# Equality matrices of a table look-up built from sources copied into PSUM, and looked-up blocks in the first sweep too, in a four-layer graph network

## The chip, the cores and the metric

One NeuronCore of a Trainium2 chip runs the whole kernel. The metric is the device time of one execution in microseconds (us); lower is better. TensorE (PE) multiplies and transposes, VectorE (DVE) and ScalarE (ACT) work element by element, GpSimd (POOL) issues the indirect gathers, SyncE (SP) issues loads. They meet through semaphores alone.

## The reference, cut to what matters

A graph has 3125 nodes of 64 features and 103125 edges `src -> dst`, sorted by `dst`. Four layers follow one another, each with a layer norm before it and a residual after it:

```
edge_index = jnp.stack([src, dst])
h = jnp.maximum(_layernorm(x, axis=-1), 0.0)
x = x + _L0_gnn_ref(h, edge_index, ...)        # twice: x + segment_sum(x[src], dst)
...
x = x + _L1_gnn_ref(h, ..., edge_type_4)       # twice: normed sum of H[etype, src]
...
x = x + _L2_gnn_ref(h, ..., edge_type_8, ...)  # attention, softmax over the edges of a dst
...
x = x + _L3_gnn_ref(h, ...)                    # segment_max over the edges of a dst
```

Layer 0 is what the change is about. It aggregates twice, and each time takes `x[src]`, a row of 64 numbers of a table of 3125 rows, for every edge, and sums the rows of each run of equal `dst`.

## The kernel before, in words

**Blocks and sweeps.** Edges are cut into blocks of 512. A sweep is a pass over all of them. The two sweeps of layer 0 and the two of layer 1 are made by `sweep_pairs`, which works on 101 pairs of blocks: block b of the first half of the edges in partitions 0 to 63, and block b of the second half in partitions 64 to 127. Below, "block" means such a pair. The first sweep unrolls a turn of 6 blocks (`per`), the others a turn of 12; `all_blocks` writes the turn into a hardware loop and puts the side work (`side`) between turns.

**One fetched block.** GpSimd issues 8 indirect gathers (line 985) of 128 rows each into one of `per` slots of `G`. Block u may be gathered once block u - `per` has been turned. TensorE turns the block with 4 transposes into the bank `ps[u % 2]` (line 1017). VectorE scans it along the 512 edges with the flags `hold` (line 1081), which restarts the sum at each new `dst`. TensorE turns the result back with 4 transposes (line 1026), ScalarE copies it out of PSUM (line 1097) and stores it. SP loads the flags, six blocks ahead, and the indices.

**One looked-up block.** In the second sweep, every fourth block (`LOOK = 4`, blocks 3, 7, ...: 25 of 101) has no gathers. The table stays in SBUF, split into three bf16 pieces whose sum is the f32 row (`split`, `pieces`). For each of the 25 columns of nodes k, VectorE makes a matrix of zeros and ones, "edge e has node k of partition p as its source", and TensorE multiplies it by the pieces and adds up: 5 chunks of 5 columns, 3 pieces, 2 halves, 150 matmuls of 512 columns (line 1000). The matrix of a chunk comes from two instructions, one a half, each over 5 x 512 elements (line 1055): the source numbers, a broadcast int16 row in SBUF, are compared with `node_grid`, an int16 tile in SBUF that holds node k of partition p 512 times over. ScalarE fills `node_grid` ahead of the second sweep (line 1108). Three chunk buffers (`OHR`) lie in `PA` and `PB`.

**The order.** On VectorE, `body(u)` makes chunks for the coming look-up (one per block for the first three blocks of a group, two before the scan of the looked-up block itself) and then scans block u. On TensorE, `body(u)` turns or looks up block u + 1, waits for scan u, and turns u back. A look-up thus stands in front of the back-turn of the block before it. `onehot_up` tells TensorE that a chunk is made; `looked` tells VectorE that a chunk was used.

**Side work of the first sweep** (`first_side`), all between turns on VectorE: before turn 2 it makes the index tables and counts rows (`count_rows`), before 6 `find_ends`, before 8 `index_runs` and `piece_flags`, before 10 `count_kinds`, before 12 `spread_counts`, before 15 `norms`. GpSimd gathers 25 times more at turn 4 (`gather_rows`, line 350), ScalarE starts zero fills of `spread_d`.

**After the first sweep** GpSimd gathers each node's last row, and TensorE, ScalarE and VectorE compute the first half of layer 0 in a chain of small steps, before the second sweep can begin.

Of the kernel before, what the change touches and what calls it, by code (L numbers as in the profile page):

```python
# [60 lines left out]
LOOK = 4  # L61
# [19 lines left out]
def build(nc, A, out):  # L81
    with ExitStack() as ctx:
# [52 lines left out]
        EX = sb("EX", [128, 3, CPB, RW])  # L135
# [11 lines left out]
        cap = sb("cap", [D, FLAGS, BLK], BF16)  # L147
        held = sb("held", [RW, 2, BLK])
        prod = sb("prod", [RW, 2, BLK])
        act_sb = sb("act_sb", [D, 2, BLK])  # L150
# [48 lines left out]
        def scan_pieces(v, dst, flag, flag_min, val, op0, op1, rest, back):  # L199
# [13 lines left out]
            L.step(v, v.tensor_copy(srow[:, 0, 0:PQ], ps[2][0:1, 0:PQ]))  # L213
            L.step(v, v.tensor_copy(srow[:, 1, 0:PQ], ps[2][0:1, PQ:2 * PQ]))
# [9 lines left out]
            L.step(v, v.tensor_copy(scol[:, 2:3], ps[3][0:PQ, 0:1]))  # L224
            L.step(v, v.tensor_tensor_scan(dst[:, w], flag[:, w], val[:, w], scol[:, 2:3], op0, op1))

        def carry_pe(pe, c, back):

            pe.wait_ge(carry_req, c)
            pe.matmul(ps[2][0:1, 0:PQ], scol[:, 0:1], ident[0:PQ, 0:PQ], start=True, stop=True)  # L230
            pe.matmul(ps[2][0:1, PQ:2 * PQ], scol[:, 1:2], ident[0:PQ, 0:PQ], start=True, stop=True).then_inc(carry_row, 1)
            pe.wait_ge(carry_back, c)

            init = srow[:, 2, 1:PQ + 1] if back else srow[:, 2, 0:PQ]
            pe.matmul(ps[3][0:PQ, 0:1], init, ones[0:1, 0:1], start=True, stop=True).then_inc(carry_col, 1)
# [28 lines left out]
        nat_srcs = PC[:, 3200:3200 + HEADS].bitcast(I32)  # L264
        src16 = gn128.rearrange("p k f -> p (k f)")[:, 0:HEADS // 2].bitcast(I16)
# [14 lines left out]
        def load_types(sp):  # L280
            for dst, src in ((em3(srcs), em(A["src_it"])), (em3(pair_srcs), em(A["src_pair"])), (em3(t4s), em(A["t4_pair"])),
                             (em3(t8s), em(A["t8_it"])),
                             (nat_srcs, A["src_nat"].rearrange("(p f) -> p f", p=128)),
# [33 lines left out]
        def count_rows(v):  # L317

            L = dve_line
            v.wait_ge(types_in, 96)  # L320
            L.step(v, v.tensor_copy(src16, nat_srcs))
# [6 lines left out]
            L.step(v, v.tensor_copy(node_no[:, :], nid_i))  # L328
# [11 lines left out]
        def store_indices(sp):  # L340
# [3 lines left out]
            sp.dma_start(src16_d.rearrange("(p f) -> p f", p=128), src16).then_inc(idx_out, 16)  # L344
# [17 lines left out]
        def exchange_ends(sp):  # L362

            sp.wait_ge(ends_up, 1)
            sp.wait_ge(idx_out, 48)
# [544 lines left out]
        def load_messages(sp, i, u):  # L910
# [8 lines left out]
        onehot = [[t[0:NP, j * CHUNK * BLK // 2:(j + 1) * CHUNK * BLK // 2].bitcast(BF16).rearrange("p (k e) -> p k e", e=BLK)  # L919
                   for t in (PA, PB)] for j in range(OHR)]  # L920
# [1060 lines left out]
```

## Time and profile before

| | us |
|---|---|
| median of 3 runs | 6971.35 (6963.77 to 6971.4) |
| the profiled execution | 6964.51 |
| its span, first to last instruction | 6962.8 |
| of the span: busy POOL / PE / DVE / ACT | 4915.6 / 3266.7 / 2630.3 / 742.0 |

The profiled execution lies within the runs, 7 us under their median. A stage between two sweeps is seen in the profile by gathers that pause; the four paired sweeps lie at 45 to 1150, 1215 to 2124, 2204 to 3225 and 3284 to 4306 us. The granted clock is given as a share of 2.4 GHz.

### The profile page before, as it was taken

The numbers are of one execution on the slowest core, as the hardware profiler recorded it, in microseconds if no ns is written. First come the engines' busy times: TensorE is split into PE (matmuls) and PEld (weight loads), VectorE is DVE, ScalarE is ACT, GpSimd is POOL, SyncE is SP. The second block draws the span as 40 slices with busy tenths as digits, with TensorE's granted clock in tenths as the row PEclk, the third lists the DMA queues.
The fourth block names the chain that finished last, engine by engine and source line by source line (L and its number), as shares of the span: only waits on it lengthen the run. The fifth ranks groups of instructions, "written<-read, shape, count | busy, mean of one in ns | idle before, by whom it ended". The sixth has DMA issues, their size and how long they took to land. (4 is left out here: it accounts for less than half of the span.)

```text
span 6962.8 us, 63825 instructions
## 1 busy us (share of the span) xinstructions
PE 3266.7 (47%) x13214; PEld 1715.7 (25%) x13214; DVE 2630.3 (38%) x3084; ACT 742.0 (11%) x1350; POOL 4915.6 (71%) x4982
## 2 busy tenths in 40 slices
PE   1111122566664222223222223577777364999996
PEld 1111121333332111111111111222222153333332
DVE  2212311555553111211112122244444576666664
ACT  0000001100001000001000000111111121222221
POOL 5777876777775777776777777477777334777776
PEclk9999999877775555555555555555555576555555
DMA  4454332333332333332333333444554295444443
GB/s 102 107 122 114 93 92 52 74 74 75 75 72 59 65 66 67 65 67 62 65 67 65 67 65 68 120 121 122 131 129 128 72 255 147 110 110 110 111 111 86
DMA packets 785028, 655.06 MB, mean 94 GB/s; under 512 B 334599, under 2 KB 694796, under 8 KB 780818
## 3 DMA queue, kind: packets, MB, share of 16 engines
q0 software_dynamic: 184640, 201.19, 17.7%
q1 hardware_dynamic: 321190, 231.42, 12.1%
q10 hardware_dynamic: 279092, 221.24, 9.7%
q8 instruction: 42, 0.69, 0.0%
q14 instruction: 64, 0.52, 0.0%
HBM read 405.97 MB, written 247.02 MB: 94 GB/s over the span
## 5 line engine op out<-in xcount | busy, mean ns | idle before, releaser
L985 POOL DMA_INDIRECT G<-tab_d,idx x3032 | 3053.7, 1007 | 1061.3 <-issue 967.0
L710 POOL DMA_INDIRECT G<-tab_d,idx x1616 | 1545.1, 956 | 520.1 <-issue 488.3
L1017 PE MATMUL ps<-ident,GS 128*128 128x128 f32 x808 | 219.6, 427 | 1587.2 <-DVE GS L1065 1587.2
L1081 DVE TENSOR_TENSOR_SCAN run<-hold,run,ps 128x512 f32<-128x512 bf16 x404 | 515.3, 1275 | 1135.2 <-PE ps L1017 962.1
L1065 DVE TENSOR_TENSOR GS<-G,scal 128x256 f32<-128x256 f32 x404 | 155.1, 425 | 1633.1 <-DMA G<-tab_d,idx 1633.1
L1017 PE MATMUL ps<-ident,G 128*128 128x128 f32 x708 | 168.9, 385 | 1193.7 <-DMA G<-tab_d,idx 1193.7
L1097 ACT ACTIVATE O<-ps 128x512 f32<-128x512 f32 x404 | 241.3, 597 | 3818.1 <-PE ps L1026 3799.4
L734 PE MATMUL ps<-ident,G 128*76 128x128 f32 (+1 forms) x1616 | 418.2, 414 | 330.2 <-DMA G<-tab_d,idx 285.1
L1017 PEld LDWEIGHTS ps<-ident,GS 128*128 128x128 f32 x808 | 144.5, 217 | 1663.5 <-issue 1599.9
L785 DVE TENSOR_TENSOR_SCAN held<-hold,held,ps 76x512 f32<-76x512 bf16 (+1 forms) x404 | 509.5, 1261 | 42.0 <-PE ps L722 29.0
L807 DVE TENSOR_TENSOR prod<-ps,held 76x512 f32<-76x512 f32 (+1 forms) x404 | 276.7, 685 | 624.5 <-PE ps L734 594.8
L1026 PE MATMUL ps<-ident,run 128*128 128x128 f32 x1616 | 419.9, 410 | 109.1 <-DVE run L1081 82.9
L722 PE MATMUL ps<-ident,EX 128*76 128x128 f32 (+1 forms) x1616 | 426.5, 418 | 46.5 <-DMA EX<-spread_d 46.5
L1000 PE MATMUL ps<-PA,node_tiles 125*64 125x512 bf16 x1875 | 436.8, 397 | 0.0
L1000 PE MATMUL ps<-PB,node_tiles 125*64 125x512 bf16 x1875 | 436.7, 397 | 0.0
L1017 PEld LDWEIGHTS ps<-ident,G 128*128 128x128 f32 x708 | 114.7, 197 | 1240.3 <-issue 1165.1
L734 PEld LDWEIGHTS ps<-ident,G 128*76 128x76 f32 (+1 forms) x1616 | 225.5, 164 | 786.3 <-issue 761.6
L758 PE MATMUL ps<-act_sb,w3bt 64*64 64x512 f32 x404 | 396.4, 1083 | 0.0
L751 PE MATMUL ps<-prod,w 76*4 76x512 f32 x404 | 372.8, 1024 | 38.8 <-DVE prod L807 20.2
L820 DVE TENSOR_TENSOR_SCAN run<-cap,run,ps 64x512 f32<-64x512 bf16 x202 | 256.9, 1272 | 336.7 <-PE ps L758 336.7
L722 PEld LDWEIGHTS ps<-ident,EX 128*76 128x76 f32 (+1 forms) x1616 | 257.4, 172 | 406.5 <-issue 322.6
L1026 PEld LDWEIGHTS ps<-ident,run 128*128 128x128 f32 x1616 | 302.9, 221 | 205.7 <-issue 203.9
(271 smaller groups left out, 3272.6 us busy)
## 6 DMA issues: line engine op xcount, KB each, us to landing
scan_d<-O ACTq DMA_DIRECT2D x505, 256.0 KB
G<-tab_d,idx POOLq DMA_INDIRECT x4648
EX<-spread_d SPq DMA_DIRECT2D x404, 152.0 KB
hold<-hold_d SPq DMA_DIRECT2D x404, 128.0 KB
spread_d<-PC ACTq DMA_DIRECT2D x28, 1152.0 KB
msg_d<-G ACTq DMA_DIRECT2D x202, 128.0 KB, 2.4
G<-msg_d SPq DMA_DIRECT2D x101, 256.0 KB, 7.2
scan_d<-O ACTq DMA_DIRECT2D x202, 128.0 KB
```

The source lines that it names most:

```text
L710: g.indirect_dma_start(G[:, u, c, 0:width], None, table, bass.IndirectOffsetOnAxis(ap=idx[:, u // GRP, q:q + 1], axis=0)).then_inc(gathere ...
L722: last = pe.transpose(ps[2 + u % 2][0:W, c:BLK:CPB], EX[:, u % 3, c, 0:W], ident[:, :])
L734: last = pe.transpose(ps[u % 2][0:W, c:BLK:CPB], src[:, c, cc], ident[:, :])
L751: pe.matmul(ps[4 + u % 2][0:4, :], w4[:, :], prod[:, u % 2, :], start=True, stop=True).then_inc(mixed, 1)
L758: pe.matmul(ps[4 + u % 2][0:D, :], w3bt[:, :], act_sb[:, u % 2, :], start=True, stop=True).then_inc(mixed, 1)
L785: v.tensor_tensor_scan(held[0:W, u % 2, :], hold[0:W, u % FLAGS, :], ps[2 + u % 2][0:W, :], held[0:W, (u + 1) % 2, BLK - 1:BLK], ALU.mult, ...
L807: v.tensor_tensor(prod[0:W, u % 2, :], ps[u % 2][0:W, :], held[0:W, u % 2, :], op).then_inc(joined, 1)
L985: g.indirect_dma_start(GP[:, slot(u), c, h, :], None, table, bass.IndirectOffsetOnAxis(ap=idx[:, u // 2 % 3, q:q + 1], axis=0)).then_inc(g ...
L1000: last = pe.matmul(ps[u % 2][h * D:(h + 1) * D, :], pieces[:, c * CHUNK + k, t, :], onehot[(u // LOOK * CHUNKS + c) % OHR][h][:, k, :], st ...
L1017: last = pe.transpose(ps[u % 2][:, c:BLK:CPB], src[:, c, :, :].rearrange("p h f -> p (h f)"), ident[:, :])
L1026: last = pe.transpose(ps[6 + u % 2][:, c * 128:(c + 1) * 128], run[:, u % 2, c:BLK:CPB], ident[:, :])
L1081: v.tensor_tensor_scan(run[:, u % 2, :], hold[:, u % FLAGS, :], ps[u % 2][:, :], run[:, (u + 1) % 2, BLK - 1:BLK], ALU.mult, ALU.add).then ...
```

## The change

1. A looked-up block's source numbers are first copied by VectorE from SBUF into the PSUM bank `ps[2]`, both halves in one copy of 512 f32 words. The matrix is then made by 25 instructions in place of 10: each is a `tensor_scalar` over 1024 int16 elements in PSUM (both halves), compared with one number per partition, `node_no`. Numbers carry an offset of 16384 (`TAG`), so that two int16 read as one f32 keep their bits.
2. `node_grid` and its five casts on ScalarE go. The chunk buffers and the source rows move to a new tile `work`, which other sweeps use for `EX`, `cap`, `held`, `prod` and `act_sb`.
3. The step between looked-up blocks becomes an argument, `every`. The second sweep keeps 4. The first sweep, which looked up nothing, gets `every=3`: blocks 2, 5, 8, ..., 98, which is 33 of 101.
4. The int16 source numbers and `node_no` are made before the first sweep and not in its side work: a load of 416 KB, one VectorE instruction over 832 elements, an iota and an instruction over 25 elements come in front; the memset of `held` moves behind the fourth sweep.
5. VectorE makes chunk 0 of the next look-up right after chunk 4 of the present one, ahead of the scan of the looked-up block. The carries of the side work use `ps[4]` and `ps[5]`. SP's loads of side work wait until the table is split.

```diff
-        onehot = [[t[0:NP, j * CHUNK * BLK // 2:(j + 1) * CHUNK * BLK // 2].bitcast(BF16).rearrange("p (k e) -> p k e", e=BLK)
-                   for t in (PA, PB)] for j in range(OHR)]
-        node_grid = PC[0:NP, 0:NK * BLK // 2].bitcast(I16).rearrange("p (k e) -> p k e", e=BLK)
+        onehot = work[0:NP, 0:OHR * CHUNK * BLK].bitcast(BF16).rearrange("p (j k e) -> p j k e", j=OHR, k=CHUNK)
+        src_ps = ps[2][0:NP, :]
...
-            is_look = lambda u: look is not None and u % LOOK == LOOK - 1
+            is_look = lambda u: look is not None and u % every == every - 1
...
                         if c == 0:
                             wait_for(v, src_in[l], landed(src_in[l], i, l, n_look, 16, n_look))
-                        if c == 2:
-                            wait_for(v, turned_, through(turned_, i, u + 1 - LOOK, per))
-                        else:
-                            lo, co = (l - 1, c + 2) if c < OHR else (l, c - OHR)
+                            wait_for(v, onehot_up, group(onehot_up, i, l - 1, CHUNKS - 1, CHUNKS))
+                            v.tensor_copy(src_ps, src_rows[l].bitcast(F32)).then_inc(src_up, 1)
+                            wait_for(v, src_up, group(src_up, i, l, 0, 1))
+                        if c == 1:
+                            wait_for(v, turned_, through(turned_, i, u + 1 - every, per))
+                        elif c != 2:
+                            lo, co = (l - 1, OHR) if c == 0 else (l, c - OHR)
                             wait_for(v, looked, group(looked, i, lo, co, CHUNKS - 1))
-                        for h in range(2):
-                            ins = v.tensor_tensor(onehot[(l * CHUNKS + c) % OHR][h],
-                                                  src_rows[l][:, h, :].unsqueeze(1).to_broadcast([NP, CHUNK, BLK]),
-                                                  node_grid[:, c * CHUNK:(c + 1) * CHUNK, :], ALU.is_equal)
+                        for k in range(CHUNK):
+                            n = c * CHUNK + k
+                            ins = v.tensor_scalar(onehot[:, c % OHR, k, :], src_ps.bitcast(I16), node_no[0:NP, n:n + 1], None, ALU.is_equal)
                         ins.then_inc(onehot_up, 1)
+
+                    def match_ahead(i, u, left):
+
+                        r = u % every
+                        if left >= every - 1 - r:
+                            for c in range(r + 1, CHUNKS if r == every - 1 else r + 2):
+                                match(i, u - r + every - 1, c)
+                        if r == every - 1 and left >= every:
+                            j = u + every
+                            match(i + j // per, j % per, 0)
...
-                        for c in range(CHUNKS):
-                            k = slice(c * CHUNK, (c + 1) * CHUNK)
-                            a.copy(node_grid[:, k, :], bcast(node_no[0:NP, k], BLK)).then_inc(grid_up, 1)
...
+                L.step(v, v.tensor_scalar(src16, nat_srcs, float(TAG), None, ALU.add))
...
-        sweep_pairs(tab_d, A["src_pair"], BODY // 2, side=first_side)
+        sweep_pairs(tab_d, A["src_pair"], BODY // 2, side=first_side, look=hn, every=3)
...
-        sweep_pairs(tab_d, A["src_pair"], BODY, look=hn, side={
+        sweep_pairs(tab_d, A["src_pair"], BODY, look=hn, every=4, side={
```

## Rows read from the trace of the kernel before

**Rows 1.** The page: the span and two engines' busy tenths in 40 slices.

```profile
span 6962.8 us, 63825 instructions
...
POOL 5777876777775777776777777477777334777776
PEclk9999999877775555555555555555555576555555
```

**Rows 2.** Windows by stage: sweep 1, stage between, sweep 2, sweep 3.

```profile
core 0: us, PE busy (x) PEld busy (x) DVE busy (x) ACT busy (x) POOL busy (x), PEclk, DMA share, GB/s
...
45.00:1150.20 1105.20, 212.34 (x880) 174.08 (x880) 247.73 (x215) 59.59 (x100) 846.25 (x834) 1.00 0.43 102
1150.20:1215.50 65.30, 23.96 (x68) 12.28 (x68) 14.65 (x27) 13.35 (x22) 25.31 (x25) 1.00 0.14 34
1215.50:2125.00 909.50, 571.54 (x4467) 322.10 (x4467) 485.08 (x363) 75.29 (x109) 710.70 (x609) 0.80 0.33 73
...
2203.50:3225.00 1021.50, 221.24 (x808) 146.05 (x808) 199.84 (x305) 60.31 (x101) 764.60 (x809) 0.50 0.32 65
```

**Rows 3.** POOL's groups in sweeps 1, 2, 3: busy, mean ns | idle before.

```profile
L985 POOL DMA_INDIRECT G<-tab_d,idx x808 | 816.3, 1010 | 290.4 <-issue 290.1 <-PE ps L1017 0.3
L350 POOL DMA_INDIRECT PC<-in_dst_rows,small x25 | 29.8, 1192 | 7.6 <-issue 7.6
...
L985 POOL DMA_INDIRECT G<-tab_d,idx x608 | 709.8, 1167 | 212.5 <-issue 185.0 <-POOLq L1316 27.4
...
L985 POOL DMA_INDIRECT G<-tab_d,idx x808 | 763.9, 945 | 286.5 <-issue 245.9 <-POOLq L1449 40.6
```

**Rows 4.** POOL's timeline: first and last gather of sweep 2 (608): start, duration.

```profile
1215.52 0.94 POOL L985 DMA_INDIRECT G<-tab_d,idx  x1 [27.44 <-POOLq L1316]
...
2110.44 1.10 POOL L985 DMA_INDIRECT G<-tab_d,idx  x1 [0.31 <-issue]
```

**Rows 5.** Timelines of POOL and DVE in sweep 2, around chunks being made.

```profile
1308.15 0.94 POOL L985 DMA_INDIRECT G<-tab_d,idx  x1 [0.30 <-issue]
1309.40 1.69 POOL L985 DMA_INDIRECT G<-tab_d,idx  x1 [0.30 <-issue]
...
1312.80 2.26 POOL L985 DMA_INDIRECT G<-tab_d,idx  x1 [0.30 <-issue]
...
1308.81 1.47 DVE L1055 TENSOR_TENSOR PA<-O,PC 125x2560 bf16<-125x2560 int16 x1
1310.19 1.48 DVE L1055 TENSOR_TENSOR PB<-O,PC 125x2560 bf16<-125x2560 int16 x1
```

**Rows 6.** Timeline of PE in sweep 2: a look-up's matmuls and a back-turn.

```profile
1291.07 0.63 PE L1000 MATMUL ps<-PA,node_tiles 125*64 125x512 bf16 x1
...
1306.97 0.38 PE L1000 MATMUL ps<-PA,node_tiles 125*64 125x512 bf16 x1
1306.97 0.38 PE L1000 MATMUL ps<-PB,node_tiles 125*64 125x512 bf16 x1
1307.18 0.38 PE L1000 MATMUL ps<-PA,node_tiles 125*64 125x512 bf16 x1
...
1307.49 0.74 PE L1026 MATMUL ps<-ident,run 128*128 128x128 f32 x4
```

**Rows 7.** DVE's groups by form (count, busy us, mean ns) and two timeline rows.

```profile
L1081 DVE TENSOR_TENSOR_SCAN run<-hold,run,ps 128x512 f32<-128x512 bf16 x101 | 129.3, 1280 | 835.9 <-PE ps L1017 833.6 <-DVE small L337 0.6 <-DVE PC L429 0.6
...
L1343 DVE COPY node_tiles<-ps 125x512 f32<-125x512 f32 x3 | 2.1, 692 | 5.3 <-PE ps L1360 5.3
...
698.72 2.37 DVE L421 TENSOR_SCALAR PA<-PB,small 104x4096 f32<-104x4096 int32 x1
...
836.61 4.40 DVE L427 TENSOR_TENSOR PB<-PB,last_of_run 104x4096 f32<-104x4096 f32 x1
```

**Rows 8.** Timeline of DVE: its first instruction, and a wait within the side work.

```profile
14.76 1.02 DVE L1279 TENSOR_TENSOR PB<-PA 128x832 f32<-128x832 int32 x1 [14.76 <-DMA PA<-in_dst_ext]
...
718.72 0.26 DVE L213 COPY srow<-ps 1x104 f32<-1x104 f32 x1 [8.53 <-PE ps L231]
```

More of the change, by code:

```diff
@@ L60 @@
 PAIR = 2 * CPB * D
-LOOK = 4
+TAG = 16384
 CHUNK = 5
@@ L134, in build @@
         GS = sb("GS", [128, 2, CPB, 2 * D])
-        EX = sb("EX", [128, 3, CPB, RW])
+        work = sb("work", [128, OHR * CHUNK * BLK + 2 * BLK])
+        EX = work[:, 0:3 * CPB * RW].rearrange("p (s c f) -> p s c f", s=3, c=CPB)
         idx = sb("idx", [128, 3, GC], I32)
@@ L146, in build @@
         hold = sb("hold", [128, FLAGS, BLK], BF16)
[L147 to L150, printed above, removed]
+        cap = work[0:D, 1024:1024 + FLAGS * BLK // 2].bitcast(BF16).rearrange("p (s e) -> p s e", e=BLK)
+        held = work[0:RW, 2560:2560 + 2 * BLK].rearrange("p (s e) -> p s e", e=BLK)
+        prod = work[0:RW, 3584:3584 + 2 * BLK].rearrange("p (s e) -> p s e", e=BLK)
+        act_sb = work[0:D, 4608:4608 + 2 * BLK].rearrange("p (s e) -> p s e", e=BLK)
         run = sb("run", [128, 2, BLK])
@@ L958, in body @@
                             sp.dma_start(idx[:, j, :], idx_dram[i * (per // 2) + u // 2]).then_inc(idx_in[j], 16)
-                        if look is not None and u % LOOK == 0 and left >= LOOK - 1:
-                            l = u // LOOK
-                            gated(sp, onehot_up, group(onehot_up, i, l - len(src_rows), CHUNKS - 1, CHUNKS))
-                            sp.dma_start(src_rows[l], src2[i * per + u + LOOK - 1].unsqueeze(0).to_broadcast([NP, 2, BLK])
+                        if look is not None and u % every == 0 and left >= every - 1:
+                            l = u // every
+                            gated(sp, onehot_up, group(onehot_up, i, l - n_look, 0, CHUNKS))
+                            sp.dma_start(src_rows[l].rearrange("p (h e) -> p h e", h=2),
+                                         src2[i * per + u + every - 1].unsqueeze(0).to_broadcast([NP, 2, BLK])
                                          ).then_inc(src_in[l], 16)
@@ L1071, in body @@
                             scale_rows(i, u + 1)
-                        r = u % LOOK
-                        if look is not None and left >= LOOK - 1 - r:
-                            for c in ((r,) if r < OHR else range(OHR, CHUNKS)):
-                                match(i, u - r + LOOK - 1, c)
+                        if look is not None:
+                            match_ahead(i, u, left)
                         wait_for(v, turned_, through(turned_, i, u + 1, per))
@@ L1118, in sweep_pairs @@
             if look is not None:
-                looks = HALF // LOOK
-                add_sent((split_act, 3), (split_dve, 2), (grid_up, CHUNKS), (onehot_up, looks * CHUNKS), (looked, looks * (CHUNKS - 1)))
-                for j, s in enumerate(src_in):
-                    sent[s.num] += 16 * len(range(j, looks, len(src_in)))
+                looks = HALF // every
+                add_sent((split_act, 3), (split_dve, 2), (src_up, looks), (onehot_up, looks * CHUNKS), (looked, looks * (CHUNKS - 1)))
+                for j, s in enumerate(src_in[0:n_look]):
+                    sent[s.num] += 16 * len(range(j, looks, n_look))
         def sweep_messages():
@@ L1289, in _ @@
                 L.step(v, v.tensor_copy(PB[:, 2048:2177], PC[:, 0:129].bitcast(I32)))
+                L.step(v, v.tensor_scalar(node_no[:, :], node_i, float(TAG), None, ALU.add))
                 L.step(v, v.tensor_scalar(ident[:, :], PB[:, 2048:2176], PB[:, 2176:2177], None, ALU.is_equal))
@@ L1617, in _ @@
                 L.step(v, v.memset(G[:, :, :, 2 * D + R8:], 1.0))
+                L.step(v, v.memset(held[:, :, :], 0.0))
                 spread_and_copy(ALL[-1])
```

59 lines of the change are left out of this document (30 added, 29 removed).

## Prediction

> **What bounds the kernel now.** I read the page first, then the windows by stage, then POOL's groups in each sweep, and last the timelines of single engines. On the page POOL is busy at an even 70 to 80% through the paired sweeps, while the PE clock stands at full until the second sweep and lower after it [rows 1]. The windows show which engine sets a sweep: in sweep 3, POOL is busy 765 of 1022 us and PE and DVE near 200 each [rows 2]. The missing quarter of POOL is no waiting. A gather takes 945 ns, and 245.9 us of "issue" over 808 gathers is 0.304 us each [rows 3], so gathers stand end to end at 1.249 us. A paired sweep lasts as long as its gathers: 808 x 1.249 = 1009 us.
>
> Sweep 2 has 608 gathers, which at 1.249 would be 759 us, but they run from 1215.5 to 2111.5: 896 us [rows 4], 1.474 each. The excess is in the duration, 1167 against 945 ns [rows 3]. The timelines show when: a gather beside no DVE chunk takes 0.94 us, those beside a chunk 1.69 and 2.26 us [rows 5]. The gather is held while the DVE compares two SBUF tiles. It isn't held by a scan, which reads `hold` in SBUF and the bank in PSUM: the mean in sweep 3, with 101 scans, is 945 ns [rows 3]. The Trainium skill says the same of this in "SBUF — State Buffer", section "Who interferes with whom": a VectorE instruction with two SBUF inputs contends with a GpSimd instruction that reads SBUF, and one with at most one SBUF input outside the two-port modes doesn't. By that rule the hold would go altogether, as in the sum below.
>
> **What the change costs and gives, part by part.**
>
> *The new comparison.* None of its form is in the trace (int16 in PSUM, one number per partition). Upper bound: one element a step. The copy of 512 f32 from PSUM took 692 ns [rows 7]; a further 512 elements at the slope of the 4096-element row (4.40 us, so 1.07 ns each with its fixed part) make 692 + 548 = 1240 ns. Lower bound: two elements a step, 512 steps, 692 ns. For two a step speak two rows: the present comparison makes 2560 int16 elements in 1.48 us [rows 5], and the `tensor_scalar` with a number per partition made 4096 in 2.37 us [rows 7]. Both show the datapath at two a step, one with this dtype, one with this kind of operand. I take 692 ns. DVE instructions without a wait between them overlap a little: 1.38 us from start to start for 1.47 [rows 5], so 0.61 each. A chunk of 5 is 3.05 us (upper bound 1.15 x 5 = 5.75), 25 make 15.3 us against 10 x 1.39 = 13.9 now, and the copy into PSUM adds 0.6. Per look-up DVE pays 2 us more than now, which is hidden where POOL sets the pace.
>
> The Trainium skill, "VectorE: DVE Perf Modes", section "Why PSUM operands drop a tier", caps an op with a PSUM operand at the one-port double rate; no row here has that form. The same page's cycle table gives PSUM sources a larger fixed part, 120 cycles against 58; by it the estimate is (120 + 512) / 0.96 = 658 ns an instruction with no overlap, 0.05 more than my step, and the sum would be some 17 us later.
>
> *Look-up on PE.* Pairs of matmuls (both halves at once) start 0.215 us apart [rows 6]; a chunk is 15 pairs, 3.23 us, a look-up 75 pairs, 16.2 us. A matmul at the low clock took 0.63 instead of 0.38 [rows 6], seen at the start of a look-up after an idle stretch. A back-turn is 0.7 us, a turn about the same [rows 6].
>
> *Sweep 2.* If no gather is held, POOL needs (608 + 1) x 1.249 = 761 us in place of 896: 135 less. Per group of four blocks that is 24 x 1.249 = 30.0 us. Could something else take over? DVE: 15.3 + 0.6 + 4 scans at 1.2 = 20.7. PE: 16.2 + 7 x 0.7 = 21. Their mutual waits matter more, because chunk 0 of the next look-up needs the buffer of chunk 3. From the end of the scan before: PE turns back 0.8, has used chunk 3 at 0.8 + 12.9 + 0.2 = 13.9; DVE then makes chunk 0 (to 17.0), scans the looked-up block (its look-up ended at 17.2; to 18.4), makes chunk 1 and scans (22.7), makes chunk 2 and scans (27.0). So the ring of waits turns in 27 us, under 30. POOL keeps the sweep: -135 us. Upper bound of the gain is this; lower bound is none (a rival).
>
> The five casts into `node_grid` delay nothing that counts: POOL gathers from 1215.5 on, into free slots. They go at no gain.
>
> *Sweep 1, POOL's side.* 33 of 101 blocks lose 8 gathers: 544 x 1.249 = 679 us, and the 25 row gathers 37 us [rows 3], 717 in all, against about 1100 now (816.3 + 290.4 busy and issue). What of this is real depends on the others.
>
> *Sweep 1, the ring of waits.* Groups of three. The same ring without its last chunk and scan: DVE makes chunk 2 from 0 to 3.1, scans to 4.3, chunk 3 to 7.4 (chunk 0 was used at 4.2), chunk 4 from 7.5 to 10.6, copies to 11.2, waits for chunk 3's use at 13.9, makes chunk 0 to 17.0, scans from 17.2 to 18.4, chunk 1 to 21.5, scan to 22.7. PE has 16.2 + 5 x 0.7 = 19.7 us in it. POOL's part of a group is 16 x 1.249 = 20.0. So no longer POOL but this ring, at 22.7 us, sets sweep 1, and the gathers run ahead of it by up to six blocks.
>
> *What this uncovers: the side work.* Today DVE waits for blocks 836 of 1105 us [rows 7], and its side work of 247.7 - 129.3 = 118 us [rows 2, 7] lies in that. With DVE in the ring it is paid in full: 118 plus about 6 of gaps between its steps: 124. The two waits of 8.5 us in it [rows 8] are PE waiting for a gather; with gathers ahead, I take them as about 1. PE and POOL have nothing that could go on past it for long.
>
> *Start and end.* Splitting the table (two DVE, three ACT steps, about 8 us) is over before the first gathered block stands at 60. The second block is turned at about 70.4, and the first look-up's ring begins there. Ahead of the sweep, DVE's first instruction waits for two loads of 416 KB until 14.8 us [rows 8]; xn and these are 1.6 MB in some 13 us, a third load at that rate costs 3.3, the int16 conversion 0.6, the memset gone gives back 1.3: +2.6. Sum: 70.4 + 2.6 + 33 x 22.7 + 124 + 1.3 (last block) = 947, against 1150.2: -203 us.
>
> *Stage between the sweeps.* It runs at full clock today, as nothing had yet lowered it; after look-ups the clock stood at 0.50 in quiet stages [rows 2]. 24 us of PE work in a serial chain at half clock: between 0 and +24; I take +7, as part overlaps. Sweeps 3, 4 and the later layers are untouched: 0. The chunk buffers in `work` are used elsewhere at other times.
>
> *Sum.* 6964.5 - 203 + 7 - 135 = 6633; with about 2 for the memset's new place and small waits, **6635 us**. The profiled execution is 7 under the median of the runs, within their spread, so I leave it.
>
> **Rivals.**
>
> *A: one element a step (slower).* A chunk costs 5.75 us and DVE never waits: a group of sweep 1 is 5 x 5.75 + 0.6 + 3.6 = 33.0 us, the sweep 74.3 + 33 x 33.0 + 124 = 1287, +137. Sweep 2: 25 x (28.75 + 0.6 + 4.8) = 854, -42. With the stage +7: 7066 us. It decides from a comparison of about 1.08 us on. Against it, the two rows at two a step; for it, that no row has a 2-byte PSUM source. Chance 0.12.
>
> *B: gathers are still held.* If the hold comes of something else in the comparison (its SBUF output, the number per partition), each look-up still stretches gathers by (1167 - 945) x 608 / 25 = 5.4 us. Sweep 1 is then POOL's: 33 x 25.4 + 37 + about 50 of side work beyond the slots' lead + 60 at its ends = 985, -165; sweep 2 gains nothing. 6806 us. Against it: scans and their SBUF operands leave the gathers alone. Chance 0.12.
>
> *C: the ring is longer than drawn.* The low clock after side work or after short idle stretches, a late load of sources behind SP's side loads, or a larger fixed part of a comparison: each microsecond more per group is 33 us. With 3 to 4 us more: 6720 to 6770. The clock in sweep 2 was 0.80, not 1.00 [rows 2], which speaks for some of it. Chance 0.12.
>
> *D: the first sweep gains nothing*, since side loads or DMA landing hold DVE as long as POOL did before; only sweep 2 gives: about 6830. Chance 0.02.
>
> **How the numbers follow.** My case, 6590 to 6700, has 0.60; 0.02 is left for a comparison near its break-even of 1.08 us, which would leave the time as it is. All cases but A and that one are faster: 0.86. The range from 6580 to 6820 holds my case, B and C (0.84) less their edges. A comparison between its bounds moves the sum: each 0.1 us on it is 10 steps in the ring, 33 us. About 0.2% is what a measurement of this kernel can tell. Faster 0.86, same 0.02, slower 0.12.
>
> **What would show it.** The comparison: its mean ns in DVE's groups (692, or 1240). The hold: L985's mean in sweep 2 (945, or 1167), and first to last gather of 761 us. The ring: scans of looked-up blocks 22.7 us apart in sweep 1, DVE idle for TensorE 2 to 3 us ahead of chunk 0, POOL now waiting for turned blocks. The side work: gaps in the scans as long as its busy time. Sweep 1 from first gather to last scan: 900 us. The stage between: its granted clock. I am wrong if the comparison runs at one a step, or if PE falls to the low clock inside sweep 1, which would double a look-up.

## The result and the profile after

The changed kernel takes 6744.76 us (median of 4 runs, 6741.29 to 6745.72) against 6968.43 (median of 4, 6963.77 to 6971.4) for the kernel before: a ratio of 0.9679, 95% interval 0.9662 to 0.9695. It is faster by 224 us. Forecast were 6635 and a gain of 329, so the sign and the range hold, and the time is 110 us above the likeliest case. It lies in rival C (the ring is longer than drawn, 6720 to 6770).

The page of the changed kernel, against [rows 1]:

```profile
span 6743.0 us, 74852 instructions
...
POOL 5556554777747777776777774677777235777776
PEclk9888886888865555555555555555555585555555
```

POOL has lost its even 7s in the first seven slices (1180 us): it no longer sets the first sweep. The clock row now falls inside the first sweep, where it read full before. What the row is worth there is read under the experiments: the matmuls of that stretch took the time of the low level in the kernel before, too.

The windows by stage: sweep 1, stage between, sweep 2, stage after it, and then three windows of 2 us in sweep 1 that are read further below. [Rows 2] are their counterpart. The windows are cut at round times; the table below goes by the rows of the last scans and first gathers.

```profile
core 0: us, PE busy (x) PEld busy (x) DVE busy (x) ACT busy (x) POOL busy (x), PEclk, DMA share, GB/s
45.00:1056.00 1011.00, 727.22 (x5699) 396.60 (x5700) 814.94 (x1074) 64.28 (x103) 582.83 (x570) 0.85 0.42 111
1056.00:1120.00 64.00, 23.48 (x68) 11.99 (x68) 14.24 (x27) 12.80 (x21) 25.06 (x25) 0.52 0.14 35
1120.00:1898.40 778.40, 584.93 (x4465) 322.86 (x4466) 559.34 (x763) 63.96 (x103) 577.05 (x609) 0.83 0.41 85
1898.40:1986.60 88.20, 51.36 (x154) 34.11 (x153) 26.17 (x51) 20.43 (x69) 27.39 (x26) 0.52 0.17 53
...
97.00:99.00 2.00, 0.00 (x0) 0.00 (x0) 2.00 (x3) 0.00 (x0) 1.48 (x2) 1.00 0.63 192
99.00:101.00 2.00, 1.75 (x8) 1.08 (x10) 2.00 (x5) 0.60 (x1) 1.60 (x2) 0.51 0.50 92
...
103.00:105.00 2.00, 2.00 (x22) 0.99 (x18) 0.76 (x2) 0.00 (x0) 1.70 (x2) 1.00 0.52 142
```

The stage after sweep 2 has no row of before yet; here it is, from the windows of the kernel before:

```profile
2123.90:2203.70 79.80, 42.68 (x154) 28.91 (x153) 26.19 (x51) 20.30 (x69) 27.39 (x25) 0.57 0.19 58
```

The profiled execution is 219.8 us shorter (6744.67 against 6964.51). By stage, a sweep to the end of its last scan and a stage from there to the next sweep's first gather:

| stage | before | after | measured | forecast |
|---|---|---|---|---|
| sweep 1, to its last scan | 45 to 1150.2 | 45 to 1055.8 | -94 | -203 |
| stage between | 65.3 | 64.6 | -1 | +7 |
| sweep 2, to its last scan | 908.0 | 777.6 | -130 | -135 |
| stage after sweep 2 | 80.2 | 88.6 | +8 | 0 |
| all the rest | | | -3 | +2 |

**Sweep 2 went as drawn.** POOL's groups in sweep 1 and in sweep 2, against [rows 3]:

```profile
L980 POOL DMA_INDIRECT G<-tab_d,idx x544 | 552.9, 1016 | 432.2 <-issue 214.2 <-DMA idx<-in_src_pair 144.5 <-PE ps L1012 68.5
...
L980 POOL DMA_INDIRECT G<-tab_d,idx x608 | 576.1, 948 | 212.4 <-issue 183.2 <-POOLq L1327 27.4 <-PE ps L1012 1.8
```

And POOL's timeline: first and last gather of sweep 2, against [rows 4], and one pause in sweep 1:

```profile
458.62 0.94 POOL L980 DMA_INDIRECT G<-tab_d,idx  x1 [46.41 <-DMA idx<-in_src_pair]
...
1120.40 0.94 POOL L980 DMA_INDIRECT G<-tab_d,idx  x1 [27.38 <-POOLq L1327]
...
1881.83 0.94 POOL L980 DMA_INDIRECT G<-tab_d,idx  x1 [0.30 <-issue]
```

The mean of a gather in sweep 2 is 948 ns and no longer 1167, the 608 gathers take 762.4 us (761 forecast), and POOL waits 1.8 us in all for turned blocks: it still sets the sweep. In sweep 1 it waits 213 us for indices and turned blocks: there it doesn't set the sweep.

**The comparison and the ring.** DVE's groups by form, from 45 to 1130 us (the [rows 7] of sweep 1):

```profile
L1054 DVE TENSOR_SCALAR work<-ps,node_no 125x1024 bf16<-125x1024 int16 x827 | 555.2, 742 | 147.6 <-PE ps L995 146.0 <-DVE small L334 0.3 <-DVE PC L425 0.3
L1086 DVE TENSOR_TENSOR_SCAN run<-hold,run,ps 128x512 f32<-128x512 bf16 x101 | 128.4, 1272 | 35.8 <-PE ps L1012 29.2 <-PE ps L995 6.3 <-DVE run L1086 0.4
```

A comparison takes 742 ns for 1024 elements: two a step, near the lower bound. The idle time ahead of scans fell from 836 us [rows 7] to 36; DVE is busy 815 of 1011 us, and of the rest most (146 us) is a wait for the look-up's matmuls. One group of three in its timelines, first DVE, then PE:

```profile
97.83 1.27 DVE L1086 TENSOR_TENSOR_SCAN run<-hold,run,ps 128x512 f32<-128x512 bf16 x1
99.02 3.36 DVE L1054 TENSOR_SCALAR work<-ps,node_no 125x1024 bf16<-125x1024 int16 x5
102.29 1.27 DVE L1086 TENSOR_TENSOR_SCAN run<-hold,run,ps 128x512 f32<-128x512 bf16 x1
104.80 6.68 DVE L1054 TENSOR_SCALAR work<-ps,node_no 125x1024 bf16<-125x1024 int16 x10 [1.24 <-PE ps L995]
111.58 0.69 DVE L1045 COPY ps<-work 125x512 f32<-125x512 f32 x1
114.59 3.38 DVE L1054 TENSOR_SCALAR work<-ps,node_no 125x1024 bf16<-125x1024 int16 x5 [2.31 <-PE ps L995]
117.89 1.27 DVE L1086 TENSOR_TENSOR_SCAN run<-hold,run,ps 128x512 f32<-128x512 bf16 x1
```

```profile
95.34 0.60 PE L1012 MATMUL ps<-ident,G 128*128 128x128 f32 x4
99.25 1.10 PE L1021 MATMUL ps<-ident,run 128*128 128x128 f32 x4 [3.31 <-DVE run L1086]
100.27 17.43 PE L995 MATMUL ps<-work,node_tiles 125*64 125x512 bf16 x150
117.64 0.75 PE L1021 MATMUL ps<-ident,run 128*128 128x128 f32 x4
```

The order is the one drawn: chunk 0 waits 2.31 us for the use of chunk 3, as forecast ("2 to 3 us"). What wasn't drawn is on PE. It stands idle 3.31 us ahead of the back-turn, while DVE makes a chunk and scans. The granted clock is 1.00 in the windows up to 99 us and 0.51 from 99 to 101 (of 2.4 GHz, so its lower level); it is back at 1.00 from 103 on. The back-turn costs 1.10 us and not 0.74 [rows 6], and the look-up 17.43 and not 16.2. Over the sweep a look-up takes 18.1 us on average; against the 16.38 of one that runs fast throughout (`warm`, below) that is as if 8 of its 75 pairs ran at the low clock, an estimate from pairs 0.42 and 0.215 us apart. Undisturbed groups of three, from the first scan of one to the first of the next, last 24.3 to 26.0 us, 25.1 on average, against 22.7 drawn.

### The profile page after: what moved, and what is told of

Read it like the earlier page. It is cut to its first block and busy times, and to the rows that moved or that the text cites. A ratio compares the mean times of both kernels' runs of the same rounds, so it can differ in the third digit from the quotient of the medians.

```text
span 6743.0 us, 74852 instructions
## 1 busy us (share of the span) xinstructions
PE 3794.4 (56%) x18032; PEld 1937.9 (29%) x18032; DVE 3270.7 (49%) x4344; ACT 735.0 (11%) x1348; POOL 4517.7 (67%) x4719
## 5 line engine op out<-in xcount | busy, mean ns | idle before, releaser
L980 POOL DMA_INDIRECT G<-tab_d,idx x2768 | 2657.7, 960 | 1210.9 <-issue 889.2
L706 POOL DMA_INDIRECT G<-tab_d,idx x1616 | 1544.4, 956 | 520.3 <-issue 488.0
L1054 DVE TENSOR_SCALAR work<-ps,node_no 125x1024 bf16<-125x1024 int16 x1450 | 975.0, 741 | 348.5 <-PE ps L995 346.0
L995 PE MATMUL ps<-work,node_tiles 125*64 125x512 bf16 x8700 | 1044.8, 406 | 0.0
L995 PEld LDWEIGHTS ps<-work,node_tiles 125*64 125x64 bf16 x8700 | 509.0, 117 | 525.8 <-issue 128.9
L803 DVE TENSOR_TENSOR work<-ps,work 76x512 f32<-76x512 f32 (+1 forms) x404 | 276.6, 685 | 625.4 <-PE ps L730 598.2
L781 DVE TENSOR_TENSOR_SCAN work<-hold,work,ps 76x512 f32<-76x512 bf16 (+1 forms) x404 | 509.3, 1261 | 42.7 <-PE ps L718 29.5
L718 PE MATMUL ps<-ident,work 128*76 128x128 f32 (+1 forms) x1616 | 426.6, 419 | 47.3 <-DMA work<-spread_d 47.2
L754 PE MATMUL ps<-work,w3bt 64*64 64x512 f32 x404 | 396.6, 1084 | 0.0
L747 PE MATMUL ps<-work,w 76*4 76x512 f32 x404 | 370.4, 1018 | 39.1 <-DVE work L803 19.8
L718 PEld LDWEIGHTS ps<-ident,work 128*76 128x76 f32 (+1 forms) x1616 | 257.9, 172 | 406.9 <-issue 322.9
L482 POOL DMA_INDIRECT node_tiles<-scan_d,end_idx x150 | 155.2, 1035 | 149.8 <-POOLq L942 78.0
```

The source lines that it names most:

```text
L706: g.indirect_dma_start(G[:, u, c, 0:width], None, table, bass.IndirectOffsetOnAxis(ap=idx[:, u // GRP, q:q + 1], axis=0)).then_inc(gathere ...
L718: last = pe.transpose(ps[2 + u % 2][0:W, c:BLK:CPB], EX[:, u % 3, c, 0:W], ident[:, :])
L747: pe.matmul(ps[4 + u % 2][0:4, :], w4[:, :], prod[:, u % 2, :], start=True, stop=True).then_inc(mixed, 1)
L754: pe.matmul(ps[4 + u % 2][0:D, :], w3bt[:, :], act_sb[:, u % 2, :], start=True, stop=True).then_inc(mixed, 1)
L781: v.tensor_tensor_scan(held[0:W, u % 2, :], hold[0:W, u % FLAGS, :], ps[2 + u % 2][0:W, :], held[0:W, (u + 1) % 2, BLK - 1:BLK], ALU.mult, ...
L980: g.indirect_dma_start(GP[:, slot(u), c, h, :], None, table, bass.IndirectOffsetOnAxis(ap=idx[:, u // 2 % 3, q:q + 1], axis=0)).then_inc(g ...
```

## The experiments

Each time is compared with runs of the kernel before on the same chip: 6965.08 us for `second_only`, `warm`, `turns12` and `every6`; 6977.5 for `sbuf_source`, `chunk0_late` and the two with `count_twice`; 6971.1 for `find5`, `turns12_find2` and `turns12_warm`; 6969.88 for `split_loads`. "Sweep 1 ends" is the end of its last scan, 1055.8 us in the changed kernel. Diffs are against the changed kernel unless another is named.

**`second_only`: only the second sweep looks up with the new comparison.**

```diff
-            sp.wait_ge(split_act, 3)
...
-        sweep_pairs(tab_d, A["src_pair"], BODY // 2, side=first_side, look=hn, every=3)
+        sweep_pairs(tab_d, A["src_pair"], BODY // 2, side=first_side)
```

> The new comparison in the second sweep alone; the first sweep fetches all 101 blocks as before. Theory (what the change gives is the sum of two independent parts): sweep 2's gathers take 762 us instead of 896 and nothing else moves, so 6968 - 134 = about 6835 us, and the first sweep ends as before, near 1150 us. Rival (the freed gathers need the changed first sweep too, or the stage after sweep 2 gives some of it back): 6845 or more. What is missing to the changed kernel's 6745 is then the first sweep's own part, about 90.

Measured 6841.22 us, ratio 0.9822 (0.9806 to 0.9838). Sweep 1 ends at 1151.2, as in the kernel before, and sweep 2's gathers take 762.4 us, as in the changed kernel. So the new comparison is worth 124 us alone, and the look-ups of sweep 1 the other hundred. The stage after sweep 2 in the windows of this kernel:

```profile
1995.50:2084.10 88.60, 51.34 (x154) 34.07 (x153) 26.61 (x51) 20.45 (x69) 27.78 (x26) 0.52 0.17 52
```

It is as long as in the changed kernel, so sweep 1's look-ups don't cause its extra 8 us. Nor does the new comparison: `before_count_twice` below, which has neither, shows the same stage.

**`sbuf_source`: the comparison reads the sources from SBUF** (the copy to PSUM is still made and unused; SP reloads the source row only after the last chunk).

```diff
-    ins = v.tensor_scalar(onehot[:, c % OHR, k, :], src_ps.bitcast(I16), node_no[0:NP, n:n + 1], None, ALU.is_equal)
+    ins = v.tensor_scalar(onehot[:, c % OHR, k, :], src_rows[l], node_no[0:NP, n:n + 1], None, ALU.is_equal)
```

> The changed kernel, but its comparisons read the int16 sources from SBUF (the copy into PSUM stays and is not read; the source row is reloaded only after the last chunk). Theory (PSUM as source is what keeps the comparison off the port that gathers need): the comparison gets faster, about 0.35 to 0.45 us, and gathers beside it are held, their mean above 1.2 us in sweep 2, so that sweep 2 is longer than 762 us, by up to 130; the kernel takes 6780 to 6900 us. Rival (fewer, shorter instructions with one tensor source hold nothing): gathers stay at 945 ns, the ring shortens by 10 x 0.3 us a group in sweep 1, about 6650 us.

Measured 6762.07 us, ratio 0.9696 (0.968 to 0.9712), beside 0.9679 for the changed kernel on its chip. DVE's group in sweep 1, POOL's in sweep 2, and a stretch of POOL's and DVE's timelines in sweep 2:

```profile
L1054 DVE TENSOR_SCALAR work<-work,node_no 125x1024 bf16<-125x1024 int16 x835 | 350.7, 486 | 240.5 <-PE ps L995 238.8 <-DVE small L334 0.3 <-DVE PC L425 0.3
...
L980 POOL DMA_INDIRECT G<-tab_d,idx x608 | 623.6, 1026 | 211.8 <-issue 182.2 <-POOLq L1327 26.9 <-PE ps L1012 2.7
```

```profile
1305.41 0.94 POOL L980 DMA_INDIRECT G<-tab_d,idx  x1 [0.30 <-issue]
1306.66 1.06 POOL L980 DMA_INDIRECT G<-tab_d,idx  x1 [0.30 <-issue]
...
1309.51 1.36 POOL L980 DMA_INDIRECT G<-tab_d,idx  x1 [0.30 <-issue]
...
1306.35 2.04 DVE L1054 TENSOR_SCALAR work<-work,node_no 125x1024 bf16<-125x1024 int16 x5
...
1309.50 2.04 DVE L1054 TENSOR_SCALAR work<-work,node_no 125x1024 bf16<-125x1024 int16 x5
```

The comparison falls from 742 to 486 ns, and gathers beside it are held again: 1.06 to 1.36 us in place of 0.94, a mean of 1026 against 948. Sweep 1, which DVE and PE set, ends 34 us earlier; sweep 2, which POOL sets, has gathers for 809.8 us, 47 more. The source in PSUM is a slower instruction that leaves POOL alone. The Trainium skill says both in "VectorE: DVE Perf Modes", section "Why PSUM operands drop a tier" (a PSUM operand limits the op to the one-port double rate), and in "SBUF — State Buffer", section "Who interferes with whom" (`tensor_scalar` in a two-port mode contends with GpSimd). The second calls the other engine fully blocked for the instruction; here a gather beside five such comparisons (2.04 us) is 0.1 to 0.4 us longer in the rows shown, and not by the whole chunk. Whether each single comparison of 486 ns blocks it fully isn't shown.

**`warm`: PE kept busy ahead of each look-up of sweep 1** by 12 matmuls of 512 columns whose results nothing uses.

```diff
+                        if every == 3 and u % every == 0:
+                            for _ in range(12):
+                                pe.matmul(ps[3][0:D, :], pieces[:, 0, 0, :], warm_cols, start=True, stop=True)
                         wait_for(pe, scanned, through(scanned, i, u + 1, per))
```

> In the first sweep's groups of three, 12 matmuls of 512 columns into an unused PSUM bank are put where TensorE waits 3.3 us for a scan ahead of each look-up; their result is not used. Theory (each look-up starts at the low clock after that wait, which costs 0.4 us in the back-turn and 1 to 2.6 us in the look-up, and the look-up is in the ring): looks take 16.4 instead of 17.3 to 18.9 us, groups 23.3 instead of 25.2, the sweep is 50 to 65 us shorter, 6685 to 6695 us. Rival (the low clock is beside the ring, which is VectorE's own time, or the added matmuls delay the back-turn): same as the changed kernel within 10 us, or slower.

Measured 6725.02 us, ratio 0.9656 (0.9639 to 0.9672). PE's timeline in sweep 1:

```profile
503.74 2.78 PE L1021 MATMUL ps<-node_tiles 125*64 125x512 bf16 x12
507.11 0.72 PE L1025 MATMUL ps<-ident,run 128*128 128x128 f32 x4 [0.60 <-DVE run L1090]
507.77 16.38 PE L996 MATMUL ps<-work,node_tiles 125*64 125x512 bf16 x150
...
553.51 1.10 PE L1025 MATMUL ps<-ident,run 128*128 128x128 f32 x4 [23.79 <-DVE run L1090]
554.53 18.36 PE L996 MATMUL ps<-work,node_tiles 125*64 125x512 bf16 x150
```

With the gap filled the look-up takes 16.38 us and the back-turn 0.72; behind a longer gap (side work) it is 18.36 and 1.10 again. The mean look-up is 16.7, undisturbed groups take 23.0 to 23.2 us and not 25.1. So the low clock at a look-up's start is shown, at about 2.1 us a group. But sweep 1 ends only 25 us earlier, at 1030.3, where 33 x 2.1 = 69 was there to gain. Groups behind side work grew: 28.0, 36.6, 37.3 and 40.0 us occur, and scans wait 38.7 us for turned blocks where it was 29.2. A gather in this sweep 1 takes 1035 ns on average, so with the 0.30 between them 16 of them are 21.4 us of a group of 23.1. How the lead of the gathers is lost in detail wasn't settled.

**`turns12`: sweep 1 in turns of 12 with every fourth block looked up,** as sweep 2; the side work at half its turn numbers.

```diff
-            "vector": {2: count_rows, 6: find_ends, 8: lambda v: (index_runs(v), piece_flags(v)), 10: count_kinds,
-                       12: spread_counts, 15: norms},
+            "vector": {1: count_rows, 3: find_ends, 4: lambda v: (index_runs(v), piece_flags(v)), 5: count_kinds,
+                       6: spread_counts, 7: norms},
...
-        sweep_pairs(tab_d, A["src_pair"], BODY // 2, side=first_side, look=hn, every=3)
+        sweep_pairs(tab_d, A["src_pair"], BODY, side=first_side, look=hn, every=4)
```

> The first sweep gets turns of 12 blocks and looks up every fourth, as the second does (25 of 101), its side work at half the turn numbers. Theory (ring of 29 us per four blocks beside 30 us of gathers; twelve blocks of lead cover most of the side work): 608 gathers x 1.249 = 759, plus 37 and about 50 of held gathers, and some of the side work: the sweep ends at 920 to 960 us instead of 1056, the kernel takes 6610 to 6650 us. Rival (side work on VectorE is paid in full whatever the lead, as the ring is full): 25 x 29.3 + 150 + 60 = 943 + the start, the sweep ends near 985, about 6675 us.

Measured 6683.49 us, ratio 0.9597 (0.9581 to 0.9613). Sweep 1 ends at 994.2: 62 us better, short of the 920 to 960 expected. Ordinary groups of four take 28.8 to 30.5 us, about 24 gathers at 1.249; groups with side work are still longer (64.7 with `count_rows`). POOL's group in this sweep 1:

```profile
L978 POOL DMA_INDIRECT G<-tab_d,idx x608 | 628.0, 1033 | 292.7 <-issue 225.7 <-DMA idx<-in_src_pair 62.1 <-PE ps L1010 4.6
```

POOL waits 4.6 us in all for turned blocks, so the gathers set this sweep until the last of them ends at 960.0. The forecast left out 62 us of waits for indices, and the 34 us from there to the last scan.

**`turns12_find2` and `turns12_warm`.** The first moves `find_ends` one turn ahead in `turns12`; the second adds to that the 12 unused matmuls of `warm`. The diff is against `turns12`, its last three lines in `turns12_warm` alone:

```diff
-            "vector": {1: count_rows, 3: find_ends, ...
+            "vector": {1: count_rows, 2: find_ends, ...
...
+                        if every == 4 and sent[split_act.num] == 0 and u % every == 1:
+                            for _ in range(12):
+                                pe.matmul(ps[3][0:D, :], pieces[:, 0, 0, :], warm_cols, start=True, stop=True)
```

> The first sweep in turns of 12 with every fourth block looked up, and find_ends one turn earlier (before turn 2, not 3), so that SP doesn't wait at its turn 4. Theory (late indices cost the group of 37.7 us at turn 3 to 4 some 8 us): 6675 us. Rival (ring and side work alone set this sweep): 6683 us as without it.

> As turns12_find2, and 12 unused matmuls in the first sweep ahead of each look-up, where TensorE waits for a scan. Theory (the ring of 29 to 30 us starts at the low clock; without that it is 27, below the 30 us of gathers, and side work is partly covered): the sweep ends 20 to 40 us earlier than with turns12_find2, 6640 to 6660 us. Rival (gathers at 30 us a group set it already): same as turns12_find2 within 8 us.

Both take 6685.24 us, ratios 0.9592 (0.9578 to 0.9607) and 0.9591 (0.9577 to 0.9606): no change from `turns12`. The earlier `find_ends` took the waits for indices from 62.1 to 55.6 us only, so late indices as a whole remain untested there. In PE's timeline of `turns12_warm`

```profile
382.94 4.69 PE L1019 MATMUL ps<-node_tiles 125*64 125x512 bf16 x12
...
388.24 16.38 PE L994 MATMUL ps<-work,node_tiles 125*64 125x512 bf16 x150
```

each look-up runs at 16.38 us, where it was 16.9 to 18.9 in `turns12`, and ordinary groups stay at 28.5 to 30.7. The gain of warm look-ups is nothing where gathers already set the group.

**`every6`: sweep 1 looks up every sixth block,** 17 of 101, one in each turn of 6, its chunks spread over the turn.

```diff
-            is_look = lambda u: look is not None and u % every == every - 1
+            six = every == 6
+            is_look = lambda u: look is not None and u % every == (2 if six else every - 1)
...
+                        if six:
+                            r = (u + 3) % 6
+                            if left == per or u <= 2:
+                                for c in {0: (1,), 1: (2,), 4: (3,), 5: (4,)}.get(r, ()):
+                                    match(i + (u + 5 - r) // 6, 2, c)
+                                if r == 5 and left == per:
+                                    match(i + 1, 2, 0)
+                            return
```

> The first sweep looks up every sixth block (17 of 101, block 2 of each turn) instead of every third. Theory (in the changed kernel the ring of waits between VectorE and TensorE sets the first sweep, and side work is paid in full; with half the look-ups the gathers set it again and cover side work and ring): 672 gathers x 1.249 = 839 us, 37 of row gathers and about 50 of gathers held by the side work's two-tile instructions, so the sweep ends near 985 us instead of 1056, and the kernel takes about 6675 us. Rival (fewer look-ups give less, since each saves 8 gathers that set the sweep): slower than the changed kernel by 16 x 10 us / 2, about 6820 us.

Measured 6681.52 us, ratio 0.9593 (0.9577 to 0.9609), the fastest with `turns12`. POOL's group in sweep 1:

```profile
L988 POOL DMA_INDIRECT G<-tab_d,idx x672 | 686.9, 1022 | 256.1 <-issue 248.6 <-DMA idx<-in_src_pair 6.0 <-PE ps L1003 0.9
```

POOL has 128 gathers more than in the changed kernel and waits 7 us in all, not 213. Sweep 1 ends at 987.5, 68 us earlier, with half the look-ups: where POOL sets the pace, the side work is covered again.

**`before_count_twice` and `after_count_twice`: one piece of side work doubled** (27 us, same result), in the kernel before and in the changed one.

```diff
-            for k in range(NK):
+            for k in [*range(NK), *range(NK)]:
                 L.step(v, v.tensor_scalar(PB[0:NP, 0:HEADS], heads, nid[:, k:k + 1], 0.0, ALU.is_le, ALU.add,
```

> The kernel before, with the 25 counting instructions of the side work done twice (28 us more of VectorE at turn 2 of the first sweep, same result). Theory (side work is covered while gathers set the sweep): under 10 us, 6968 to 6978. Rival (it was on the path already): 28 us, 6996.

> The changed kernel, with the 25 counting instructions done twice (28 us more of VectorE at turn 2 of the first sweep). Theory (the look-ups uncovered the side work): the full 28 us, 6773. Rival (the gathers' lead covers it): under 10 us, 6745 to 6755.

Before: 6975.63 us, ratio 0.9998 (0.9988 to 1.0007). DVE's groups in its sweep 1:

```profile
L1081 DVE TENSOR_TENSOR_SCAN run<-hold,run,ps 128x512 f32<-128x512 bf16 x101 | 129.3, 1280 | 809.5 <-PE ps L1017 806.9 <-DVE small L337 0.6 <-DVE PC L429 0.6
L334 DVE TENSOR_SCALAR_CACHE_REDUCE PB<-PB,small 125x832 f32<-125x832 f32 x50 | 53.9, 1079 | 1.8
```

The added 27 us come out of the scans' idle time (835.9 in [rows 7], 809.5 here). Changed: 6774.89 us, ratio 0.9706 (0.969 to 0.9722). Its group with `count_rows` grows from 58.2 to 86.3 us, and sweep 1 ends at 1080.5 and not 1055.8. Side work was free before; now 25 us of the 27 added are paid in sweep 1, and 21 in the time (a gain of 203 us on this chip for 224).

`before_count_twice` also says what the clock row is worth. Windows of 400 us in sweep 1, first of the kernel before, then of `before_count_twice`; then the latter's stages between the sweeps and after sweep 2:

```profile
300.00:700.00 400.00, 69.85 (x288) 56.48 (x288) 76.56 (x63) 21.51 (x36) 306.13 (x309) 1.00 0.46 114
...
300.00:700.00 400.00, 69.83 (x288) 56.45 (x288) 75.41 (x63) 21.42 (x36) 306.10 (x309) 0.50 0.46 114
1151.70:1216.70 65.00, 23.95 (x68) 12.26 (x68) 14.61 (x27) 13.31 (x22) 25.15 (x25) 0.50 0.14 34
2127.20:2215.40 88.20, 51.60 (x154) 34.34 (x154) 26.15 (x51) 20.44 (x69) 27.01 (x25) 0.52 0.17 54
```

The row says 1.00 in one and 0.50 in the other, and PE's busy time is the same. The back-turns of the kernel before in that window:

```profile
L1026 PE MATMUL ps<-ident,run 128*128 128x128 f32 x144 | 38.2, 421 | 0.0
```

They average 421 ns, against 420 in `before_count_twice`, and four in a row take 1.06 us and not the 0.74 of [rows 6]. So PE ran at the pace of the low level through sweep 1 of the kernel before, whatever the row said. No look-up is needed for the row to fall: here it falls at 230 to 260 us, with none in the sweep.

**`chunk0_late`: chunk 0 of the next look-up (and the copy) behind the scan** of the looked-up block, where the change has it ahead.

```diff
-                        if r == every - 1 and left >= every:
+                    def match_next(i, u, left):
+
+                        if u % every == every - 1 and left >= every:
...
+                        if look is not None:
+                            match_next(i, u, left)
```

> The copy into PSUM and chunk 0 of the next look-up are made behind the scan of the looked-up block instead of ahead of it, nothing else. Theory (the ring sets sweep 1): chunk 0 no longer lies beside the look-up's last chunk, and 3.3 + 0.7 us a group are added to the ring: 33 x 4 = 130 us in sweep 1; in sweep 2 the ring grows from 29 to 33 us against 30 of gathers, 25 x 3 = 75 us; the kernel takes about 6950 us. Rival (gathers or the amount of VectorE work set sweep 1, not its order): within 15 us of the changed kernel.

Measured 6955.8 us, ratio 0.9971 (0.996 to 0.9983). Groups of sweep 1 take 28.5 to 29.9 us, sweep 1 ends at 1164.1, and sweep 2's gathers take 835.8 us. The place of one chunk is worth some 200 us: the ring of waits is real, and without that place it would have taken nearly the whole gain.

**`find5`: `find_ends` before turn 5 and not 6.** One group at turn 7 lasts 34.0 us; the theory was that SP waits for `find_ends` there and brings the indices late.

```diff
-            "vector": {2: count_rows, 6: find_ends, 8: lambda v: (index_runs(v), piece_flags(v)), 10: count_kinds,
+            "vector": {2: count_rows, 5: find_ends, 8: lambda v: (index_runs(v), piece_flags(v)), 10: count_kinds,
```

> The changed kernel with find_ends one turn earlier on VectorE (before turn 5, not 6). In the changed kernel SP reaches its own side work at turn 7 while VectorE is still in turn 5, waits there for find_ends, and the index loads behind it come late: gathers pause 46 us. Theory (that pause empties the gathers' lead, and the group at turn 7, 34.0 us instead of 25.3, pays for it): the pause goes, that group takes about 25.5 us, the sweep ends 9 us earlier, about 6736 us. Rival (the lead covered the pause and the group is long for another reason): no change within 3 us, and a group near 34 us stays.

Measured 6748.62 us (5 runs), ratio 0.9682 (0.9669 to 0.9695), no change; that group stays at 34.5. The theory fell. SP's queue in the changed kernel shows another:

```profile
419.54 1.02 SPq L367 DMA_DIRECT2D PA<-in_dst_ext  x1
...
426.07 0.37 SPq L367 DMA_DIRECT2D PC<-in_dst_ext  x1
...
427.23 0.37 SPq L952 DMA_DIRECT2D idx<-in_src_pair  x1
```

The index load is issued at 427 us, right behind 12 loads of 416 KB (5 MB, the rows left out are most of them), and lets POOL gather at 458.62 only.

**`split_loads`: 6 of the 12 loads one turn later** (the side work that needs them moves too).

```diff
+            load_pieces(sp, (0, 1))
...
-            "sync": {1: load_types, 4: store_indices, 7: exchange_ends, 9: load_kinds},
+            "sync": {1: load_types, 4: store_indices, 7: exchange_ends, 8: lambda sp: load_pieces(sp, (2, 3)), 10: load_kinds},
...
+            "vector": {2: count_rows, 6: find_ends, 8: index_runs, 9: piece_flags, 11: count_kinds,
+                       13: spread_counts, 15: norms},
```

> The changed kernel, with the twelve loads of 416 KB that SP issues at its turn 7 split into six there and six at turn 8, and the side work that needs them one turn later (piece_flags, count_kinds, spread_counts). The run with find_ends earlier showed that SP doesn't wait for find_ends: the index load stands behind these 5 MB in SP's queue and lands 30 us later. Theory: with half of them in front it lands some 15 us after its issue, twice, within the gathers' lead; the group at turn 7 falls from 34.0 to 25 to 27 us, the pause of 46 us becomes two of 25 at most, and the sweep ends 6 to 9 us earlier: 6736 to 6739 us. Rival (two short pauses cost what one long one did, or the moved steps wait for their loads): no gain within 4 us.

Measured 6736.33 us (5 runs), ratio 0.9665 (0.9651 to 0.9678). POOL's timeline has two pauses in place of the one of 46.41:

```profile
439.91 0.94 POOL L983 DMA_INDIRECT G<-tab_d,idx  x1 [29.47 <-DMA idx<-in_src_pair]
...
494.14 0.94 POOL L983 DMA_INDIRECT G<-tab_d,idx  x1 [14.55 <-DMA idx<-in_src_pair]
```

The group at turn 7 falls from 34.0 to 24.5 us and sweep 1 ends at 1044.4, 11 earlier. The trace shows the cause; in the time alone the step is within the two intervals.

## Why the prediction was right, and where it was off

**Right: the comparison.** Two elements a step. Taken were 692 ns and a step of 0.61 back to back; measured were 742 and 0.66 (3.36 to 3.38 us for 5 is four steps and one full comparison). Rival A needed 1.08 us. The estimate of 658 ns from the cycle table of the Trainium skill ("VectorE: DVE Perf Modes", section "The TRN2 errata") is met by the step and not by the duration.

**Right: the hold.** 1167 to 948 ns (945 forecast). Rival B is out, and `sbuf_source` shows that it is the source in PSUM that frees the gathers.

**Right: who sets what.** POOL in sweep 2, the ring of waits in sweep 1, and side work uncovered (of 27 us added, `before_count_twice` pays 0 and `after_count_twice` 25 in sweep 1).

**Off: the ring of 22.7 us, the term 33 x 22.7.** It measured 25.1, so 33 x 2.4 = 80 us. Three parts of it are seen in the rows: the look-up (18.1 for 16.2, 1.9 us, of which 1.7 are its first pairs at the low clock, as a fast one takes 16.38), the back-turn ahead of it (0.4), and 15 comparisons on the ring at 0.66 for 0.61 (0.7). They come to 3.0; the drawing was 0.6 too long elsewhere. `warm` shows the clock's part: 2.1 us a group. The prediction had drawn PE's idle time without pricing it, though [rows 6] held a matmul of 0.63 at a look-up's start, and the back-turns of sweep 1 took 1.06 us throughout. It was named as rival C and given too little chance: the time fell where that rival had it, and not in the main case of 6590 to 6700.

**Off: side work, the term of 124.** The long groups of sweep 1, apart from its first, exceed 25.1 us by 153 in sum: 29 more. Three groups hold it: turn 4, where POOL's 25 row gathers delay the blocks (+8.2; the prediction counted them on POOL alone, as hidden); turn 7, the index load behind 5 MB (+8.8, shown by `split_loads`); and turn 14, where PE's 64 small matmuls of side work stand on the ring (12). That "gathers run ahead by up to six blocks" didn't cover the first two. Start and end were about 1 less than taken: 80 + 29 - 1 = 108, the whole gap of sweep 1 (1055.8 for 947).

**Off: the stage between, +7.** The premise was a wrong reading: "It runs at full clock today". The row fell from 1.00 to 0.52, yet PE is busy 23.48 us where it was 23.96, and with the row at 0.50 in `before_count_twice` it is 23.95. The matmuls of this stage already took the time of the low level, so there was no price left to pay. What a full clock would make of this stage, no run here shows.

**Not forecast: +8 after sweep 2.** PE is busy 51.4 us for the same 154 matmuls where it was 42.7, at a clock of 0.52 for 0.57. It isn't an effect of the change: `before_count_twice`, with the old comparison and no look-up in sweep 1, has 51.60 us of PE and a stage of 88.2 us at 0.52. It is the profiled execution of the kernel before that stands out, with a stretch at the full level in this stage. Why that one execution had it stays open, so 8 us of the comparison by stage belong to no part of the change.

**Right by number: sweep 2**, 762.4 us of gathers for 761.

**What is left to gain.** 33 look-ups in sweep 1 are too many: `every6` with 17 and `turns12` with 25 look-ups are both some 60 us faster than the changed kernel, each gain taken on its own chip. With 544 gathers POOL idles while DVE and PE carry ring and side work one after the other; with 672 it is busy throughout, and the side work costs nothing.

## What to carry to other kernels

When work is moved off the pacing engine, draw the ring of waits that takes over with the clock its idle gaps leave (read from durations of matmuls, not from the clock row alone), and add all work that the old pace covered. Move only as much as keeps the old pacer just busy: it hides side work, and the new ring doesn't. An instruction that is slower alone (742 for 486 ns) can be the faster choice when it leaves the neighbour's engine alone.

## What the runs showed of the hardware

- A clock row of 1.00 isn't proof of fast matmuls: from 300 to 700 us of sweep 1 the kernel before has 1.00 and back-turns of 421 ns, `before_count_twice` 0.50 and 420 ns. Matmul durations decide. Why the row reads 1.00 there isn't shown.
- In the changed kernel, once PE had done a look-up, a wait of 3.31 us was followed by a clock of 0.51 and a back-turn of 1.10 us in place of 0.74; 12 unused matmuls in that wait took it back to 0.72 and the look-up to 16.38 us.
- The same comparison of 1024 int16 elements takes 742 ns from PSUM and 486 from SBUF, and the latter stretches gathers from 948 to 1026 ns on average.
- An index load issued behind 5 MB on SP's queue let its gathers start 31 us later (427.23 to 458.62).
